# Shift rows ahead of stack copies on SyncE in the three-layer attention pipeline

## The edit

In each step SyncE copies the shift rows before the stacks, where it did it the other way round. The third piece of a job's stacks (queries of the second half) goes one step later than before, behind the shift of group 1, and the fourth (keys of the second half) five steps later, behind the shift of group 2. The first two pieces keep their steps. Nothing is computed differently and no copy is added or removed.

```diff
                     for step in STEPS_ALL:
-                        for e, at in ((0, -22), (1, -20), (2, -16), (3, -16)):
-                            b = batch_at(step, at)
-                            if b is not None:
-
-                                if e % 2 == 0 and b >= 2:
-                                    sp.wait_ge(unit_psum, 2 * STEPS * (b - 2) + 16 * (e // 2 + 1))
-                                stack(b, e)
                         b, g = max_at(step - 1)
                         if b is not None:
 
...
                                     sp.dma_start(qst[at:at + 1, b % 2, 2 * g:2 * g + 2, :].bitcast(F32),
                                                  shift[par * 8:(par + 1) * 8, g, w, :].bitcast(F32))\
                                       .then_inc(shifted[g], 16)
+                        for e, at in ((0, -22), (1, -20), (2, -15), (3, -11)):
+                            b = batch_at(step, at)
+                            if b is not None:
+
+                                if e % 2 == 0 and b >= 2:
+                                    sp.wait_ge(unit_psum, 2 * STEPS * (b - 2) + 16 * (e // 2 + 1))
+                                stack(b, e)
```

## The computation

```python
x = x + 0.5 * _L1_ffn_ref(_layernorm(x), ...)    # causal attention
x = x + _L1_attn_ref(_layernorm(x), ...)         # full attention
x = x + 0.5 * _L1_ffn_ref(_layernorm(x), ...)    # causal attention

# full attention (the causal one differs in its projections, its mask and a causal tril)
q = (x @ wq.T + bq).reshape(B, S, H, Hd).transpose(0, 2, 1, 3)
...
scores = jnp.einsum('bhqd,bhkd->bhqk', q, k) / jnp.sqrt(jnp.asarray(Hd, x.dtype))
weights = jax.nn.softmax(scores, axis=-1)
out = jnp.einsum('bhqk,bhkd->bhqd', weights, v)
out = out.transpose(0, 2, 1, 3).reshape(B, S, D)
return out @ wo.T + bo
```

## Baseline

| what | before |
|---|---|
| time, median of 3 runs | 2124.21 us (2118.54 to 2147.93) |
| the profiled execution's own time | 2130.71 us |
| its span | 2129.0 us |
| its mean granted TensorE clock | 0.872 |
| busy: TensorE / VectorE / ScalarE / GpSimd | 1712.1 / 1431.9 / 919.5 / 825.9 us |
| chain that ended last: TensorE, SyncE's queue, VectorE, issue, DMA | 40%, 7%, 5%, 4%, 4% |
| in that chain: SPq L1154 (stacks), DMA qst<-shift, SPq L1173 (shifts) | 5%, 4%, 2% |
| qst<-hi, kst<-hi, qst<-lo, kst<-lo: us from issue to landing | 4.2, 5.8, 5.1, 6.4 |

### One profiled run, no edit

How to read it: one execution, slowest core, us unless ns; L and a number is a source line. 1 busy time by engine, 2 the same in 40 slices (tenths; PEclk the granted TensorE clock), 3 DMA queues, 4 the chain that set the end, 5 groups by cost and what they waited for, 6 DMA issues and landing times.

```text
span 2129.0 us, 31389 instructions
## 1 busy us (share of the span) xinstructions
PE 1712.1 (80%) x9258; PEld 811.3 (38%) x9261; DVE 1431.9 (67%) x4235; ACT 919.5 (43%) x1452; POOL 825.9 (39%) x1225
## 2 busy tenths in 40 slices
PE   3338339985482379999999999999999999999987
PEld 1136215552361134443444333333333344444433
DVE  6763346757533267777777888888888777776774
ACT  2102012212120135555555576766767655554544
POOL 3637621212476424444444422222222344444433
PEclk9569669997696568989998999999999988888979
DMA  8214300002243364444443434433344444443420
GB/s 294 92 56 144 94 23 0 0 0 79 71 139 90 55 82 62 62 61 62 61 62 48 57 52 59 61 52 54 51 59 61 61 62 71 71 67 54 70 35 22
DMA packets 101708, 141.33 MB, mean 66 GB/s; under 512 B 21291, under 2 KB 58936, under 8 KB 100544
## 3 DMA queue, kind: packets, MB, share of 16 engines
q1 hardware_dynamic: 88992, 119.34, 32.8%
q0 software_dynamic: 9216, 16.82, 2.9%
q10 hardware_dynamic: 3360, 3.48, 0.5%
HBM read 41.49 MB, written 29.36 MB: 33 GB/s over the span
## 4 chain that ended last, share of the span: by engine, by line
PE 40%; SPq 7%; DVE 5%; issue 4%; DMA 4%; ACT 4%; POOL 1%; DVEq 1%; POOLq 0%
PE pb L1390 9%; PE pb L1278 9%; PE pb L1345 8%; PE pb L1326 6%; SPq L1154 5%; PE pb L1294 5%; DMA qst<-shift 4%; ACT probs L1198 3%; SPq L1173 2%; PE pb L1311 1%; DVE pb L1428 1%; PE pb L1368 1%; DVE x_sb L1472 1%; PE pb L1359 1%; DVE o_t L1462 1%
## 5 line engine op out<-in xcount | busy, mean ns | idle before, releaser
L1198 ACT ACTIVATE probs<-pb 128x1024 f32<-128x1024 f32 (+3 forms) x768 | 619.3, 809 | 469.2 <-PE pb L1278 467.9
L1088 POOL TENSOR_SCALAR_AFFINE_SELECT probs<-probs 128x256 f32<-128x256 f32 x512 | 208.0, 407 | 493.4 <-ACT probs L1198 484.1
L1424 DVE TENSOR_REDUCE before_max<-pb 128x2 f32<-128x256 f32 (+2 forms) x384 | 262.1, 682 | 203.3 <-PE pb L1294 203.1
L1278 PE MATMUL pb<-qst,kst 50*128 50x512 f32 (+3 forms) x1536 | 354.9, 460 | 47.5 <-DMA qst<-shift 40.1
L1421 DVE TENSOR_REDUCE row_max<-pb 128x2 f32<-128x1024 f32 x256 | 310.7, 1216 | 79.3 <-PE pb L1294 76.7
L1390 PE MATMUL pb<-probs,v_aug 128*32 128x512 f32 (+3 forms) x3072 | 348.8, 528 | 1.0 <-DVE turned L1450 0.5
L1278 PEld LDWEIGHTS pb<-qst,kst 50*128 50x128 f32 x1536 | 150.8, 194 | 519.0 <-issue 330.1
L1428 DVE CUSTOM_DVE_ANT_0 pb<-pb,mask_ts 128x128 f32<-128x128 f32 x1024 | 273.0, 308 | 38.5 <-PE pb L1294 37.8
L1294 PE MATMUL pb<-kst,qst 48*128 48x512 f32 (+3 forms) x1536 | 289.6, 375 | 7.7 <-ACT probs L1198 3.1
L1115 POOL TENSOR_TENSOR lo<-proj,hi 128x512 fp32r<-128x512 f32 x96 | 121.9, 1270 | 146.7 <-ACT hi L1228 139.9
L1294 PEld LDWEIGHTS pb<-kst,qst 48*128 48x128 f32 x1536 | 157.0, 202 | 30.7 <-ACT probs L1198 21.2
(11 more groups left out here) (189 smaller groups left out, 2146.3 us busy)
## 6 DMA issues: line engine op xcount, KB each, us to landing
qst<-hi SPq DMA_DIRECT2D x192, 128.0 KB, 4.2
kst<-hi SPq DMA_DIRECT2D x192, 128.0 KB, 5.8
slots_dram<-work SPq DMA_DIRECT2D x128, 128.0 KB, 1.8
qst<-lo SPq DMA_DIRECT2D x96, 128.0 KB, 5.1
kst<-lo SPq DMA_DIRECT2D x96, 128.0 KB, 6.4
xn_dram<-work SPq DMA_DIRECT2D x16, 512.0 KB, 3.2
arena<-in_ffn_masks SPq DMA_DIRECT2D x8, 1024.0 KB, 7.3
qst<-shift SPq DMA_DIRECT2D x384, 4.0 KB
```

The lines of the kernel that those rows point to most:

```text
L1088: pool.affine_select(out=diagonal, in_=diagonal, compare_op=ALU.is_ge, fill=0.0, base=0, pattern=[[0, 2], [1, P]], channel_multiplier=-1). ...
L1198: act.activation(probs[:, u % TPB, 2 * n:2 * n + 2, 0:width], pb[:, bank:bank + 2, 0:width], ACT.Exp, scale=HD ** -0.5).then_inc(unit_exp, 1)
L1278: last = pe.matmul(pb[:, bank + par, 0:T - q0], kst[rows, b % 2, 2 * g + n, s * P:(s + 1) * P], qst[rows, b % 2, 2 * g + n, q0:T], start=T ...
L1424: dve.tensor_reduce(before_max[:, g, :, r % 8], pb[:, bank:bank + 2, 0:t * P], AX_X, ALU.max)
```

## Measured

Faster: a run takes 3.1% less time than it did.

The kernel after takes 2065.88 us, the median of 4 runs (2058.97 to 2071.04), beside 2131.84 us for the kernel before (2118.54 to 2147.93, now 4 runs). The ratio is 0.9685, with a 95% interval of 0.9604 to 0.9766: faster by 3%, about 66 us. The profiled execution took 2063.93 us, its span is 2062.2 us, and its mean granted clock 0.901 (before 0.872).

A forecast was written before the change was run, and what follows sets the result against it. The prediction took TensorE to bound the kernel in the two causal stages. From 2124 us it subtracted 40 us of waits for shift rows and 40 us of lowered clock, giving 2044 us, range 2008 to 2092.

The forecast's parts named there:

- the wait and its end: Second group's shift in causal jobs: copies start about 2.8 us earlier, landing some 4 us or more before TensorE asks.
- the 40.1 us go nearly whole: TensorE's idles for shift rows over the whole run, 40.1 us, nearly all vanish; ScalarE and VectorE may take a little back.
- TensorE alone bounds the causal jobs: In the two causal stages TensorE bounds the kernel, busy 415.8 of 450 us and 351.0 of 380 us.
- a second gain of 40 us from the clock: Causal stages: granted clock drops behind the stop; 88 us would return if TensorE alone set the pace, 40 us taken.
- The reserve in the forecast: Clock gain taken as 40 us, not 88, since other stops may lower the clock and other engines set part of the pace.
- The way to the slower side: Stacks make later groups' shifts land 2.7 us late in all 24 jobs: 2150 us; slower by over 2% given 0.03.

## Review

### Why the prediction was right, and where it was not

**The main cause.** In the kernel before, SyncE issued the twelve stack copies of the next job's second half ahead of the second group's shift rows. In the causal job followed through the trace the shift went out 2.8 us after it was computed, and its last copy took 5.65 us to land behind those copies, where it took 1.75 us in the last job, which has none of them. TensorE stood still for about 2.2 us in fourteen causal jobs. Behind each stop the granted clock fell to the lower level (1.2 GHz) for 3 to 20 us. The change removes the stop and with it nearly all of these falls: in eleven causal jobs with the same 3480 matmuls the time went from 626.9 to 565.6 us, the clock from 0.91 and 0.86 to 0.99, TensorE's busy time from 576.8 to 524.5 us and its idle time from 50.1 to 41.1 us. Full attention, where the waits were 0.2 to 0.9 us, kept its 454.1 us. In all, 2131.84 us became 2065.88 us, ratio 0.9685 (0.9604 to 0.9766).

**Which part of the change does it.** Any order in which the twelve copies do not all stand ahead of that shift. With the two later steps alone and the old order inside a step the kernel took 2069.8 us; with the new order and all twelve copies in one lot behind the shift, 2063.5 us; neither can be told from the 2065.9 us of the full change. The exchange of order without new steps would have left SyncE's list of copies as it was.

**Right: the wait and its end.** I forecast that the shift, copied as soon as it is computed, would be there before TensorE asks. In one causal job of the changed kernel it was computed at 984.87, its copy was started at 984.89, and TensorE went on at 992.72 without waiting. I had put it at 4 us or more ahead, and no view shows when it landed. SyncE had issued the last copy by 987.53; with the 1.75 us that such a copy took in the last job it would have landed some 3.4 us ahead, which is an estimate. Of the 40.1 us of waits for shift rows 6.7 are left, one wait at the start of the pipeline that the change leaves as it was.

**Wrong in size: "the 40.1 us go nearly whole".** I had counted all waits of TensorE for shift rows in as time to win. Of the 40.1 us only 30.7 lie in the fourteen causal jobs; 6.3 were the start of the pipeline, which the change leaves, and 3.1 were short waits elsewhere. As waits these 30.7 us went, as time they did not. In the eleven jobs 25.6 us of stops went (14.1 and 11.5), and TensorE's idle time fell by 9.0 us only: waits for VectorE's row maxima, 4.1 us before, became 17.0 us. The step that failed was that TensorE alone bounds the causal jobs. It does not at full clock: ten useless matmuls in each causal job but the first (1.42 us a job, 21 us in all) put into the changed kernel left it at 2061.1 us (2057.7 to 2063.5) beside 2065.9, not slower. In the kernel before with the same matmuls in its stops, three jobs kept the full clock though their shift was late, and took 52.3 to 52.7 us where most of the changed kernel's take 51.0; that includes the matmuls put in, which cost 0.1 to 0.2 us a job in the changed kernel. So the late shift alone costs about 1.1 to 1.6 us a job, some 20 us in fourteen jobs, an estimate from three jobs, and about half of the 40 us. Two jobs of the kernel before, without such matmuls, agree: with stops of 2.70 and 2.60 us and only 3 to 4 us at the lower level behind them they took 53.9 us, 2.9 us more than the changed kernel's, and at most 1.7 us of that is the clock.

**Right in kind, short in size: the clock.** I forecast a second gain of 40 us from the clock. The evidence that the stop made the clock fall is the kernel before with its stops partly filled by those same matmuls. It does more work, its shift rows land as late as before, and it took 2103.6 us, ratio 0.9853 (0.9799 to 0.9908), with a clock of 0.96 in the same jobs. That is 34 us from the clock, and since stops of 0.6 to 1.4 us were left and the clock still fell behind some of them, I take it as a lower bound. By the jobs the share is larger: the fourteen jobs gained 69 us, of which some 20 are the late shift, so about 50 are the clock; that is a remainder, not a measurement. The reserve in the forecast, that other stops may also lower the clock, was right: the changed kernel still has falls behind waits of 1.2 us for VectorE and one of some 24 us in its last job but one.

The two errors go opposite ways, and the sum of 80 us for a gain of 66 looks better than its terms: about 20 and 50 us where I had put 40 and 40. In the profiled executions the rest of the kernel took 2.5 us longer, mostly the tail behind the last job's first shift (68.0 instead of 64.2 us).

The Trainium skill has this mechanism on its page "TensorE: Matmul & The Clock Gate", section "HAM oscillation — how this bites in real kernels": a wait for a DMA between bursts of matmuls sends the array back to half rate, and the next burst starts slow. The trace agrees: clock 1.00 up to the stop, 0.57 in the 4 us behind one, 0.50 in the 12 us and more behind another, and no fall behind four of the thirteen stops that were partly filled. Where it differs is the length: the waits in that section's example are about 3 to 5 us, and here a fall followed stops of 1.3 to 2.8 us in fourteen of fourteen jobs, in three of them only behind a second wait, of 1.1 us for VectorE.

**The way to the slower side did not come.** I had named stacks that delay the third and fourth groups' shifts. With all twelve copies between the second and the third group's shift no job that has such copies waited for either: between two shifts lie 10 us and more, and the copies take 7.7 to 8.3 us of issuing.

**What stays open.** How long the clock stays down behind a stop. In windows of 4 us of the kernel before the mean is about 9 us over the seven stops of the first causal layer and about 13 us over those of the second, and the length of the stop does not decide it: 1.81 us was followed by some 17 us at the lower level, 2.70 us by 3 to 4. No run tells why. How the 42 us between the kernel before and the changed kernel, both with the matmuls put in (2103.6 and 2061.1 us), divide between the rest of the stops and the rest of the clock falls was not measured by itself either.

### What to carry to other kernels

A queue that issues in order is a place where bulk copies with a whole job of slack can hold up a tiny copy that is wanted in a few microseconds; look at what stands ahead of the small one, and at when each is really needed. Price a stop of TensorE by what comes behind it too: here 2.2 us of standing still cost about 5 us a job, most of it at the lower clock. To see whether an idle time or the clock behind it is what costs, fill the idle time with matmuls whose result is overwritten; if the kernel gets faster, it was the clock, and if nothing changes, TensorE was not the bound there.

### What the runs showed of the hardware

- A stop of TensorE of 1.3 to 2.8 us for the shift rows was followed within 10 us by a fall of the granted clock from 1.00 to the lower level in fourteen of fourteen causal jobs, in three of them only behind a second wait, of 1.1 us; in the changed kernel, where waits of 1.2 and 1.1 us for VectorE follow each other within 7 us, it fell in four of thirteen jobs; waits of 0.2 to 0.9 us in full attention left it at 1.00. With 1.42 us of useless matmuls inside the stop the time at the lower level in the same eleven jobs went from about 142 to about 48 us (worked out from mean clocks of 0.91 and 0.86, and 0.96, over the jobs' lengths).
- Ten matmuls of 48 rows and 512 columns, alternating between partitions 0 to 47 and 64 to 111, took 1.42 us together at full clock, 0.14 us each, though each one's own span is 0.39 us. I had put them at 0.21 us each; spans of this alternating kind overlap.
- The last of the four small shift copies (4 KB each) landed 3.6 to 5.8 us after its issue in the causal jobs of the kernel before, behind twelve stack copies of 128 KB, and 1.75 us after it in the last job, with no stack copies ahead. Issuing one of them took SyncE 0.62 to 0.70 us in the job followed through the trace.
